# Taking the filler products of TensorE out of the last stage of an eight-core AdaLN transformer kernel

**Profiler page.** One profiled execution on the slowest core, in us unless ns is written; L12 is line 12 of the kernel. 1 busy time (PEld: TensorE's weight loads), 2 busy tenths in 40 slices (PEclk: granted clock), 3 DMA queues, 4 the chain that ended last, 5 costly groups with the idle time before them and its releaser, 6 DMA issues.

```text
span 254.9 us, 4886 instructions; the slowest of 8 cores (249.9 to 254.9 us)
## 1 busy us (share of the span) xinstructions
PE 222.0 (87%) x1887; PEld 181.7 (71%) x1897; DVE 163.1 (64%) x469; ACT 111.8 (44%) x243; POOL 87.9 (34%) x102
## 2 busy tenths in 40 slices
PE   7789539599897999999999999988779687879899
PEld 5785326376554699999999999987459465657678
DVE  2224999947864574846767484747837998966530
ACT  2005553387164533253333444498379274702200
POOL 8603599555034020331001000006715576661100
PEclk9657986989999999999999999999979999999999
DMA  5996311045001100000000000000000000000010
GB/s 106 313 333 246 85 42 42 3 123 144 24 0 44 41 3 0 1 3 0 3 0 3 1 1 3 0 3 0 3 0 0 3 0 4 1 0 3 0 44 0
DMA packets 4855, 10.34 MB, mean 41 GB/s; under 512 B 608, under 2 KB 2016, under 8 KB 4704
## 3 DMA queue, kind: packets, MB, share of 16 engines
q1 hardware_dynamic: 4832, 10.03, 13.3%
HBM read 9.77 MB, written 0.26 MB: 39 GB/s over the span
## 4 chain that ended last, share of the span: by engine, by line
PE 52%; DVE 33%; POOL 5%; issue 3%; DMA 3%; ACT 3%; SPq 1%; DVEq 0%; ACTq 0%; POOLq 0%
PE bank L908 11%; PE bank L886 6%; PE bank L1019 6%; PE bank L887 5%; PE bank L888 5%; DVE negmax L1198 4%; DVE probs L1358 3%; DMA probs<-in_wd 3%; PE bank L983 3%; DVE probs L1362 3%; DVE q_t L1143 2%; PE bank L787 2%; POOL probs L440 2%; PE bank L699 2%; DVE probs L1344 2%
## 5 line engine op out<-in xcount | busy, mean ns | idle before, releaser
L1019 PE MATMUL bank<-halves 128*128 128x256 bf16 x392 | 50.8, 276 | 1.6 <-DVE x_in L1320 1.4
L1019 PEld LDWEIGHTS bank<-halves 128*128 128x128 bf16 x392 | 38.1, 99 | 9.1 <-DVE x_in L1320 1.7
L886 PE MATMUL bank<-tt_hi,gu_hi 128*128 128x256 f32 x128 | 41.0, 321 | 1.0 <-DVE hidden L1305 0.8
L630 ACT ACTIVATE silu_g<-bank 128x256 f32<-128x256 f32 x64 | 24.4, 385 | 39.9 <-PE bank L888 35.4
L408 POOL TENSOR_SCALAR vareps<-meanvar 128x2 f32<-128x2 f32 x12 | 3.0, 251 | 98.3 <-DVE meanvar L1034 98.3
L1305 DVE TENSOR_TENSOR hidden<-silu_g,bank 128x256 f32<-128x256 f32 x64 | 26.2, 414 | 16.7 <-ACT silu_g L630 16.3
L908 PE MATMUL bank<-w_down,hidden 128*128 128x128 f32 x256 | 36.5, 275 | 0.1
L887 PE MATMUL bank<-tt_lo,gu_hi 128*128 128x256 f32 x128 | 35.8, 280 | 0.0
L888 PE MATMUL bank<-tt_hi,gu_lo 128*128 128x256 f32 x128 | 35.8, 280 | 0.0
L908 PEld LDWEIGHTS bank<-w_down,hidden 128*128 128x128 f32 x256 | 32.7, 191 | 0.4
L491 POOL TENSOR_TENSOR gu_lo<-ratio,gu_hi 128x512 fp32r<-128x512 f32 x16 | 20.9, 1314 | 28.0 <-ACT gu_hi L637 27.9
(11 more groups left out here) (210 smaller groups left out, 414.3 us busy)
## 6 DMA issues: line engine op xcount, KB each, us to landing
ratio<-in_gu SPq DMA_DIRECT2D x16, 256.0 KB, 2.8
w_down<-in_L_ffn_down_proj SPq DMA_DIRECT2D x1, 2048.0 KB, 17.6
probs<-in_wd SPq DMA_DIRECT2D x3, 512.0 KB, 7.3
ratio<-in_wmod_b SPq DMA_DIRECT2D x1, 640.0 KB, 11.8
late<-in_late SPq DMA_DIRECT2D x1, 622.0 KB, 10.3
x_in<-in_L_attn_x SPq DMA_DIRECT2D x2, 128.0 KB, 7.6
out<-x_a SPq DMA_DIRECT2D x2, 128.0 KB, 1.9
ratio<-in_wmod_a SPq DMA_DIRECT2D x1, 128.0 KB, 6.1
```

Of the source, the lines that this page charges most:

```text
L630: act.activation(silu_g[:, c % 2, :], GU[i][c % len(GU[i])][:, 0:T], ACT.Silu).then_inc(silu_done.of(i), 1)
L886: pe.matmul(dst, gu_hi[:, n, c, :], tt_hi[i][:, :], start=True, stop=False, skip_group_check=True)
L1019: pe.matmul(BOUT[:, 0:2 * P], identb[:, :], maskb[:, :, :], start=True, stop=True, skip_group_check=True)
```

**Timings so far.**

| | before |
|---|---|
| time, median of 3 runs | 257.01 us (254.47 to 257.09) |
| profiled execution, its own time | 256.65 us |
| its span, slowest core (core 4) | 254.9 us |
| spans of the eight cores | 249.9 to 254.9 us |
| mean granted TensorE clock of core 4 | 0.946 |
| busy in the span: TensorE, VectorE, ScalarE, GpSimd | 222.0, 163.1, 111.8, 87.9 us |
| filler products (L1019) | 392, 50.8 us busy, 276 ns each |
| store of the result, median from issue to landing | 1.9 us |

**Task.**

```python
# layer 0: latent attention with softmax, then a top-2 of 8 experts feed-forward part
x = x + ga * L0_attn(h)
x = x + gb * L0_ffn(layernorm(x) * (1 + cb) + sb)
# layer 1
h = layernorm(x) * (1 + ca) + sa
q, k, v = split_heads(h @ w_qkv.T)
scores = (q @ k.T) * scale + alibi;  scores = where(causal, -10000, scores)
num = 0.5 * (1 + scores * rsqrt(1 + scores * scores))
probs = num / (sum(num) + 1e-6)                      # rational softmax
x = x + ga * ((probs @ v) @ w_out.T)
h = layernorm(x) * (1 + cb) + sb
base = h @ W.T
proj = l2norm(h @ Wp.T + bp);  lw = softmax(proj @ l2norm(sim) * scale4)   # 4 choices
ret = where(arange(4) == argmax(lw), lw, 0)
x = x + gb * (base + sum_k ret[k] * ((h @ Wd[k].T) @ Wu[k].T))
```

**Patch.**

`pe_warm` and its letters V are removed. The order of all other steps of TensorE, and the streams of the other engines, stay as they are.

```diff
 TENSOR_ORDER = (
...
-    "KKKKKKCKKKKCCKKKKKCKKKKCKKKKCKCKKKKCKCKKKCVVVVVVVVVVVVVVVVVVVVVVVDDVVVVVVVVVVVVVVVVVVVDVDVVVVVVVVCCC"
-    "VVVVVCVVVVVVCVVCVVVVVVVCVVVVVVVCVVDVVVVVVVDVVVVVVVDVVVVVVVVVVVVVDVVVVVVVVVVVVVVVVVVVVDDVVVVVVVVVDCDV"
-    "VVVVDCVVVVVVVVDVVVCVVVVVVVVVVVCVVVVVVVDDVVDVVVVVDVVVCCVVDDVVVVDVVVVVVVVVVVCVVVDVVVVVVVVVVCVVVVCVVVVV"
-    "VVVVVVVVVVDVCDDVDVVVVVVVVDVVDVVVVVVVVVVVVVVVVVVVVVVVVVVVVVDVDVVVVDVVVVDVVVVVVVCVVVVVVCVVVDVVVVVDVVVV"
-    "VVVVVVVVVVVVVVVVVVVVVVVVVVVVVVVVVVVVVVVVVVVVVVVVVVVVVVVVVVVVVVVVVVVVVVVVVVVVVVVVVVVVVVVVVVVVV"
+    "KKKKKKCKKKKCCKKKKKCKKKKCKKKKCKCKKKKCKCKKKCDDDDCCCCCCCCDDDDDDDCDDCDCCDDDDCCDDDCDCCDCDDDDDDDDDCCDD"
 )
...
-        def pe_warm(pe):
-
-            yield
-
-            pe.wait_ge(*x_b_ready(B - 1, 1))
-            for n in range(TENSOR_ORDER.count("V") - 1):
-                pe.matmul(BOUT[:, 0:2 * P], identb[:, :], maskb[:, :, :], start=True, stop=True, skip_group_check=True)
-                yield
         @block.tensor
         def _(pe):
             interleave(TENSOR_ORDER, {"P": pe_prepare(pe), "A": pe_a(pe, 0), "B": pe_a(pe, 1), "K": pe_k(pe),
-                                      "C": pe_c(pe, 0), "D": pe_c(pe, 1), "V": pe_warm(pe)})
+                                      "C": pe_c(pe, 0), "D": pe_c(pe, 1)})
```

More of the change, by code:

```diff
@@ L120 @@
     "KKKKBKKKKKKKKBKKKKKKKKKKKKKKKKBKKKKKKKKKBKKKKKKBKKBKKKKKKKKKKKKKKKKKKKKKKKKKKKKKCCKKCKKKKKCKKKKKKKKK"
-    "KKKKKKCKKKKCCKKKKKCKKKKCKKKKCKCKKKKCKCKKKCVVVVVVVVVVVVVVVVVVVVVVVDDVVVVVVVVVVVVVVVVVVVDVDVVVVVVVVCCC"
-    "VVVVVCVVVVVVCVVCVVVVVVVCVVVVVVVCVVDVVVVVVVDVVVVVVVDVVVVVVVVVVVVVDVVVVVVVVVVVVVVVVVVVVDDVVVVVVVVVDCDV"
-    "VVVVDCVVVVVVVVDVVVCVVVVVVVVVVVCVVVVVVVDDVVDVVVVVDVVVCCVVDDVVVVDVVVVVVVVVVVCVVVDVVVVVVVVVVCVVVVCVVVVV"
-    "VVVVVVVVVVDVCDDVDVVVVVVVVDVVDVVVVVVVVVVVVVVVVVVVVVVVVVVVVVDVDVVVVDVVVVDVVVVVVVCVVVVVVCVVVDVVVVVDVVVV"
-    "VVVVVVVVVVVVVVVVVVVVVVVVVVVVVVVVVVVVVVVVVVVVVVVVVVVVVVVVVVVVVVVVVVVVVVVVVVVVVVVVVVVVVVVVV"
+    "KKKKKKCKKKKCCKKKKKCKKKKCKKKKCKCKKKKCKCKKKCDDDDCCCCCCCCDDDDDDDCDDCDCCDDDDCCDDDCDCCDCDDDDDDDDDCCDD"
 )
```

**After the run.** The edit saved 0.81% of the run time.

Without the fillers the kernel takes 254.27 us (median of 20 runs, 253.00 to 255.31), before it 256.34 us (20 runs): ratio 0.9919, 95% interval 0.9900 to 0.9939, so 2.1 us (1.6 to 2.6) faster. The gain is about half of the forecast 4 us. It falls in the class "within 1%", which the prediction had given 0.23; the time lies in the predicted range.

The account below looks back on a forecast made before the run. The last stage was taken as bound by a chain through VectorE, GpSimd, ScalarE and small TensorE products, and by fillers at its end. -7.3 - 2 + 5.5, about -4 us, from 257.0 gives 253.0 us, range 249.0 to 256.3.

Parts of the forecast that it names:

- within 1%: Outcome class for the whole kernel: time within 1% of before, chance 0.23; faster by over 1% had 0.69.
- The trailing fillers: End of the span: 93 fillers run on after the last useful work; removing them ends it some 7.3 us earlier.
- The clock: Last stage: without fillers TensorE runs at 1.2 GHz nearly throughout, adding 5 to 6 us on the chain.
- The factor of 1.5: Low-clock price in the last stage: eight value products take 0.96 us against 0.64 us at full clock.
- 10 us of useful pieces: Useful TensorE pieces on the chain from 190 to 244.4 us, about 10 us, which the halved clock lengthens.
- The 28 fillers ahead of useful products: Filler pieces on the chain from 187 to 214 us, about 3.2 us; 2 us expected back.
- the second term: The -2 in the sum: fillers ahead of useful products on the last stage's chain, 2 us back.
- the third at its measured balance: The +5.5 in the sum: lowered clock in the last stage, predicted to add 5 to 6 us.
- The slower side: Last stage: all useful products pay 60% more on the chain, 11 us, about 261 us; slower by over 1%: 0.08.

**Why the time fell inside the predicted range, and which terms of the sum were wrong.**

The prediction was 253.0 us, 4 us faster than the 257.0 us known then. Measured were 254.27 against 256.34 us, 2.1 us faster (ratio 0.9919, interval 0.9900 to 0.9939): inside the wide range of 249.0 to 256.3 us, with half of the forecast gain. Main cause of the outcome: removing 93 fillers behind the last useful work gave 7.3 us, and removing the other 299 let TensorE's granted clock fall from 2.4 to 1.2 GHz for most of the last stage, which on balance took 5.6 us back (mean length of the stage over the cores, 71.4 us before, 77.0 us after).

- **The trailing fillers, predicted 7.3 us: right.** It was read from the end of the timeline: the last useful sum ended at 245.32 us, the store takes about 2 us, and fillers ran on to 254.67 us. With those 93 fillers alone taken out the kernel took 0.9712 of the time before (0.9662 to 0.9762), 7.4 us less, and the span ended 2.3 us behind the last sum.
- **The clock, predicted 5 to 6 us: the mechanism was right, the size agrees only on balance.** The prediction expected 1.2 GHz because the useful products were a small part of TensorE's busy time (3.4 of 12 us), and took the price from pieces at both clocks in the trace before. After the change the granted clock is 0.53, 0.50 and 0.50 in the three stretches from 208 to 244 us, where it was 1.00, and eight value products take 1.07 us instead of 0.64 us. The Trainium skill, page "TensorE: Matmul & The Clock Gate", Part 1, puts it so that the low clock is the default state and that activity releases it; by that rule, the trace agrees, 0.50 from 220 to 244 us with the fillers gone and 1.00 with them. Where the loss stands: from the second marked value products (about 210 us) to the third (about 227 us) 18.3 us instead of 16.3, and from there to the last sum 22.3 us instead of 18.3. In the first of these stretches VectorE holds 11.8 us of the chain of waits after the change and TensorE 3.3 us, so much of the price is hidden; in the second TensorE's useful pieces hold 11.2 us.
- **Why its size is partly luck.** The factor of 1.5 for the low clock came from eight value products of 0.96 us, which only in part ran at it; at the low clock throughout they take 1.07 us, a factor of 1.67, and the last four products 1.22 instead of 0.71 us. With 1.7 the prediction's own 10 us of useful pieces would have made 7 us (an estimate from these rows). And the 5.6 us are what is left after a saving that the prediction didn't count: on the chain behind the last value products, at full clock, useful TensorE pieces make 6.2 us and fillers between them 2.3 us; after the change the useful pieces make 11.2 us, the fillers none, and all other pieces 1.2 us more, together the 3.9 us by which it grew. How much the removed fillers alone would give back there at a held clock was not measured.
- **That it is the clock was shown, not only argued.** With the 93 trailing fillers out and the other 299 kept in number and place, but each cut to 16 by 16, the clock stayed at 0.50 from 220 us on, and the stage took 78.1 to 79.0 us, no better than without fillers (76.3 to 77.6 us): keeping TensorE's queue full does nothing. With the fillers kept only behind the last value products the clock was 0.50 there at first and 1.00 later, and the chain followed: 7.1 us for the part up to the attention's output products, which took 6.3 us without fillers, then 13.9 us for the part up to the last sum, which took 15.9 us without fillers and 13.5 us before. And in the run without any fillers the core whose clock came back for a while behind 213 us took 17.05 us from the second to the third mark, one whose clock stayed low 18.3 us.
- **The 28 fillers ahead of useful products, predicted to give back 2 us: wrong, and this is the step that failed.** The prediction added up the filler pieces that the chain of waits showed between 187 and 214 us, 3.2 us, and took most of it for time that would come back. With those 28 fillers out besides the trailing ones the kernel took 0.9709 of the time before, against 0.9712 with the trailing ones alone out: nothing on balance. Behind the second group, 10 fillers, the clock was 1.00 with and without them; TensorE reached the next transpose 1.1 us earlier, ScalarE took it only 0.43 us earlier because it was at other scores, and VectorE's next copy came 0.07 us earlier. A filler on the chain of waits was there since the useful product behind it was the next link; it was not what that product's reader was short of. Behind the first group, 18 fillers, ScalarE came 0.27 us earlier, but the granted clock fell (0.72 to 0.86 on all eight cores, where it had been 1.00 on six), a later copy of VectorE had to wait for slower products, and up to about 210 us it was 23.1 us instead of 22.9. So there the fillers also held the clock, and the two effects can't be fully parted. The largest piece, 1.44 us, was besides one at the low clock: it came from a core whose clock had dipped at 186 us in that run. On that core the stretch from 186 to 210 us took 24.5 us, and 23.5 us on the slowest core after the change; on a core whose clock had not dipped it was 22.9 us before, so that the change lengthened it.
- **The sum.** -7.3 - 2 + 5.5 gave -4. With the second term at 0, and the third at its measured balance of 5.6 us, it is -7.3 + 5.6 = -1.7 us, inside the measured 1.6 to 2.6 us. In this account the gain is half of the forecast one because of the second term; that the third needed no correction is not to the credit of its working.
- **The slower side** that the prediction named, 11 us from every useful product paying on the chain, did not come: the stage grew by 5.3 to 6.6 us against an undisturbed core before, as VectorE hides the price where it is busy.

**What to carry to other kernels.**

Judge filler work by place, not as a whole: here 93 of 392 fillers ran behind the last useful product and cost 7.3 us, the other 299 bought 5.6 us, and the version with only the first group out was the fast one (0.971 of before). Look at the last useful instruction and the end of the span first. A filler piece on the chain of waits is not yet a cost: ask whether the engine that reads the next product is free at that moment, and whether the clock holds without the filler. And if a clock is to be held up for a serial chain, let the fillers begin ahead of it: begun at the low clock, eight of them made the first part of the chain 0.8 us longer (7.1 against 6.3 us).

**What the runs showed of the hardware beyond what was expected.**

- The clock dips core by core in one and the same run. Before, cores 4 and 7 had a granted clock of 0.86 and 0.87 from 184 to 196 us, behind a gap of 2.0 us in TensorE's work, the other six 1.00 behind the same gap. The stage took 72.5 us on those two and 71.0 us on the six.

```profile
184.00:196.00 12.00, 10.00 (x100) 7.73 (x99) 5.93 (x15) 9.83 (x20) 3.45 (x5) 0.86 0.00 1
...
184.00:196.00 12.00, 10.50 (x117) 8.86 (x117) 7.55 (x15) 10.79 (x21) 4.49 (x6) 1.00 0.00 0
```

  These windows are those of cores 4 and 6 of the kernel before.
- What a dip costs depends on where it falls. With 18 fillers out from 187 to 191 us the clock dipped on all eight cores there. Six of them had 0.86 from 184 to 196 us, as core 4 had before, and took 71.2 to 71.3 us for the stage, not 72.5 us: their value products at the start of that stretch still took 0.64 us, those of cores 4 and 7 before 0.96 and 1.07 us. Part of the difference may be the 18 fillers themselves, which were out.
- Small products are cheap but not free in the queue: at a granted clock of 0.50, 7 fillers of 16 columns took 0.33 us and 29 took 0.88 us, so 25 ns for each further one. The Trainium skill, page "TensorE: Matmul & The Clock Gate", section "Wait — 56ns, not 53.3ns?", gives about 25 ns as the least distance of small products; the trace agrees. Here 299 of them, in among the useful work, left the kernel about 0.6% slower than none (0.9976 against 0.9919 of before).
